# Expert layer of a two-layer decoder: attention woven into the projections by tile, outputs as f16 halves shared by three engines

**Profiler page.** How to read it: one execution, slowest core, us unless ns; L and a number is a source line. 1 busy time by engine, 2 the same in 40 slices (tenths; PEclk the granted TensorE clock), 3 DMA queues, 4 the chain that set the end, 5 groups by cost and what they waited for, 6 DMA issues and landing times.

```text
span 3621.7 us, 37801 instructions
## 1 busy us (share of the span) xinstructions
PE 2820.5 (78%) x11888; PEld 1621.8 (45%) x11888; DVE 2543.0 (70%) x5131; ACT 1227.2 (34%) x2158; POOL 492.9 (14%) x337
## 2 busy tenths in 40 slices
PE   3226989986989986989988889820059899898998
PEld 2013754443754443754446643310036456465554
DVE  6985688985688984688984870157756766766767
ACT  3313327744327733327733245442310101002001
POOL 2442001331001331001330000011200000000000
PEclk9557799997799997799997899965569999999999
DMA  4001000101000101000001000050000000000000
GB/s 146 0 0 42 1 0 15 25 10 46 1 0 15 24 10 46 1 0 15 24 10 45 1 7 24 18 113 0 11 20 1 0 13 1 12 1 1 12 1 12
DMA packets 57589, 65.81 MB, mean 18 GB/s; under 512 B 27723, under 2 KB 46656, under 8 KB 56768
## 3 DMA queue, kind: packets, MB, share of 16 engines
q1 hardware_dynamic: 57408, 63.51, 6.6%
HBM read 45.22 MB, written 9.88 MB: 15 GB/s over the span
## 4 chain that ended last, share of the span: by engine, by line
PE 59%; DVE 25%; issue 6%; ACT 3%; POOL 2%; DMA 2%; DVEq 1%; SPq 0%; ACTq 0%; POOLq 0%
PE psum L1599 14%; DVE arena L542 6%; PE psum L383 6%; PE psum L1675 6%; PE psum L931 3%; PE psum L786 3%; DVE arena L537 3%; PE psum L766 3%; PE psum L1045 3%; PE psum L949 2%; PE psum L1087 2%; PE psum L777 2%; PE psum L269 1%; PE psum L373 1%; PE psum L374 1%
## 5 line engine op out<-in xcount | busy, mean ns | idle before, releaser
L1599 PE MATMUL psum<-weights,arena 128*128 128x384 f16 x3072 | 508.5, 329 | 33.1 <-issue 17.5
L383 PE MATMUL psum<-arena,weights 128*128 128x512 f32 (+1 forms) x1024 | 523.0, 593 | 5.0 <-ACT arena L458 5.0
L458 ACT ACTIVATE arena<-psum,minus_scale 128x512 f32<-128x512 f32 x512 | 350.9, 686 | 216.6 <-PE psum L383 214.8
L1599 PEld LDWEIGHTS psum<-weights,arena 128*128 128x128 f16 x3072 | 302.2, 99 | 236.9 <-issue 42.1
L1869 DVE SCALAR_TENSOR_TENSOR arena<-psum,arena 128x384 f32<-128x384 f32 x480 | 294.6, 617 | 154.5 <-PE psum L1599 152.2
L597 POOL TENSOR_TENSOR arena<-arena 128x1024 f32<-128x1024 f32 x128 | 274.0, 2141 | 600.8 <-DVE arena L542 600.2
L542 DVE TENSOR_TENSOR_SCAN arena<-weights,arena 128x1026 f32<-128x1026 f32 x128 | 293.9, 2296 | 19.3 <-ACT weights L451 3.6
L275 ACT ACTIVATE z_both<-psum 128x512 f32<-128x512 f32 x96 | 55.3, 595 | 706.8 <-PE psum L269 706.6
L1933 DVE SCALAR_TENSOR_TENSOR x_all<-psum,arena,x_all 128x256 f32 (+1 forms) x512 | 217.1, 479 | 12.4 <-PE psum L1675 9.8
L1675 PE MATMUL psum<-weights,arena 128*128 (+1 forms) x512 | 220.8, 593 | 1.5 <-ACT arena L1727 1.5
L246 POOL TENSOR_SCALAR shifted<-mean_var 128x4 f32<-128x4 f32 x40 | 10.0, 250 | 1548.2 <-DVE mean_var L223 1547.8
(11 more groups left out here) (303 smaller groups left out, 4723.3 us busy)
## 6 DMA issues: line engine op xcount, KB each, us to landing
arena<-arena SPq DMA_DIRECT2D x64, 128.0 KB, 2.3
arena<-head_inv SPq DMA_DIRECT2D x32, 256.0 KB, 3.6
weights<-in_qkv SPq DMA_DIRECT2D x2, 3072.0 KB, 17.1
weights<-gate_upT_kept SPq DMA_DIRECT2D x4, 1408.0 KB, 6.0
x_all<-in_x SPq DMA_DIRECT2D x4, 1024.0 KB, 12.2
weights<-in_cWkv SPq DMA_DIRECT2D x4, 1024.0 KB, 10.4
out<-x_all SPq DMA_DIRECT2D x4, 1024.0 KB, 4.9
weights<-downT_kept SPq DMA_DIRECT2D x4, 640.0 KB, 7.0
```

Of the source, the lines that this page charges most:

```text
L383: pe.matmul(psum[0:rows, 3 + turn % 2, :], value_and_ones(kt, hd), expd[:, i % 2, :], start=kt == 0, stop=kt == NT - 1).then_inc(pv2_done, 1)
L458: a.activation(expd[:, i % 2, :], psum[:, i % 3, :], ACT.Exp, bias=minus_scale[:, :], scale=SCALE / QK ** 2).then_inc(exp_done, 1)
L1599: last = pe.matmul(psum[:, i % PROJ_BANKS, 0:W3], zT_parts[:, of_z, c, k * P:(k + 1) * P], w_parts[:, c, e, of_w, :], start=c == 0 and j == 0,
```

**Timings so far.**

| | us |
|---|---|
| median of 3 runs (lowest to highest) | 3624.26 (3619.46 to 3625.49) |
| the profiled execution | 3623.5 |
| its span, first to last instruction | 3621.7 |
| TensorE busy in the span | 2820.5 (78%) |
| VectorE busy | 2543.0 (70%) |
| ScalarE busy | 1227.2 (34%) |
| GpSimd busy | 492.9 (14%) |

**Computes.**

```python
# after scan mixer, cross attention, quantized feed-forward, cosine attention:
x = x + _L1_xattn_ref(ctx_1024, _layernorm(x))      # dynamic time warping of ctx rows onto positions
x = x + _L1_ffn_ref(_layernorm(x), ...)

def _L1_ffn_ref(hidden, sim_matrix, gates, q_proj, k_proj, v_proj, o_proj):
    rw = _gating(hidden, sim_matrix, gates)          # softmax over the active experts, [b, t, 16]
    q = einsum('btc,ech,bte->bth', hidden, q_proj, rw)     # k, v likewise
    scores = einsum('bqh,bkh->bqk', q, k) / sqrt(128)      # causal
    ao = einsum('bqk,bkh->bqh', softmax(scores), v)
    return einsum('bth,ehc,bte->btc', ao, o_proj, rw)
```

**Change tried.**

1. Output weights are split into f16 halves like the projection weights: four squares (`square_o`) in the forward search, a second scale, and eight splits of a pair of experts (`split_o` on ScalarE, a 512-wide subtract on GpSimd) in the last seven turns backwards. The ScalarE turns with them are written out instead of looped.
2. Projections run tile by tile, experts inside, in three banks instead of four. Tile k-1's attention is placed between tile k's experts: transposes of q and k after expert 1, scores after 3, transposed probabilities after 7, values after 9 and 11, output transpose after 13. The last tile's steps lie between the output units. Probabilities go in two halves through one bank.
3. An output unit is three f16 products of 512 columns (high x high, high x low, low x high). VectorE adds the units of even number to x; ScalarE scales those of odd number into SBUF, GpSimd sums them by pairs of tiles (`add_out_pool`, 28 adds a batch), and VectorE merges that sum into x (`merge`, four a batch, the last one in the next batch). Banks are 0, 1, 2 and 7 in turn.
4. The next batch's split of z (`high_act`, `low_dve`) moves in two parts between the outputs; its preparation stays among the projections, at other tiles and one bank at a time.
5. `next2`, `end_batch` and the clearing go; semaphores count on over the batches, and all four batches are written out. SP stores a batch when its four merges are counted.

```diff
                         keep(4 * i + k, k)
                     square_part(a, 2 * (i - plain), False)
                     square_part(a, 2 * (i - plain) + 1, False)
-            with a.Fori(end, WAVES // 4) as i:
+            a.wait_ge(weights2_in, 16)
+            for i in range(end, end + O_SUMS):
+                for k in range(4):
+                    keep(4 * i + k, k)
+                square_o(a, i - end)
+            with a.Fori(end + O_SUMS, WAVES // 4) as i:
                 for k in range(4):
                     keep(4 * i + k, k)
             a.wait_ge(w_root, 2)
...
                     keep_path(4 * i + k, k)
                 split_part(a, 2 * i, False)
                 split_part(a, 2 * i + 1, False)
-            with a.Fori(DC * E // 2, WAVES // 4) as i:
+            for i in range(DC * E // 2, WAVES // 4):
                 for k in range(4):
                     keep_path(4 * i + k, k)
+                for m in ((0, 1) if i == DC * E // 2 else (i - DC * E // 2 + 1,)):
+                    split_o(a, m)
...
+        def split_o(a, m):
+            i = DC * E + m
+            a.activation(o_pairs[:, m, :], o_pairs[:, m, :], ACT.Identity, scale=o_up).then_inc(w_scaled, 1)
+            a.wait_ge(w_scaled, i + 1)
+            a.wait_ge(w_low, i - 1)
+            a.activation(o_parts[:, m, 0, :], o_pairs[:, m, :], ACT.Copy).then_inc(w_high, 1)
+
...
+            for m in range(PAIRS):
+                i = DC * E + m
+                g.wait_ge(w_low, i)
+                g.wait_ge(w_high, i + 1)
+                g.tensor_tensor(o_parts[:, m, 1, :], o_pairs[:, m, :], o_parts[:, m, 0, :],
+                                ALU.subtract).then_inc(w_low, 1)
...
+        def o_unit(u):
+
+            g, m = divmod(u // 4, PAIRS // 2)
+            return g, 2 * m + u % 2, 2 * g + u // 2 % 2
+
...
-            def project(e, k):
-                i = NT * e + k
-                if i >= PROJ_BANKS:
-                    pe.wait_ge(proj_added, i - PROJ_BANKS + 1)
+            t0, p0, u0 = NT * b, PROJ * b, O_UNITS * b
+
+            def evicted(u, of=b):
+                if u % 2 == 0:
+                    pe.wait_ge(o_added, EACH * of + u // 2 + 1)
+                else:
+                    pe.wait_ge(o_taken, EACH * of + u // 2 + 1)
+
+            def project(n):
+                k, e = tile_and_expert(n)
+                if n >= PROJ_BANKS:
+                    pe.wait_ge(proj_added, p0 + n - PROJ_BANKS + 1)
+                elif b >= 1:
+                    evicted(O_UNITS - 4 + n, b - 1)
                 for c in range(DC):
...
+            def turn_qk(j):
+                pe.wait_ge(proj_added, p0 + E * (j + 1))
+                if t0 + j >= 1:
+                    pe.wait_ge(ao_low, t0 + j)
+                for i in range(2):
+                    last = pe.transpose(psum[:, SMALL, i * P:(i + 1) * P], qkv[:, j, i * HD:(i + 1) * HD], ident[:, :])
                 last.then_inc(et_psum, 1)
...
+            def project_out(u):
+                g, m, k = o_unit(u)
+                if m < 2:
+                    pe.wait_ge(ao_low, t0 + k + 1)
+                if u >= 4:
+                    evicted(u - 4)
+                elif u < 3:
+                    pe.wait_ge(proj_added, p0 + PROJ)
+                elif more:
+                    pe.wait_ge(g_ready, b + 2)
+                elif b >= 1:
+                    evicted(O_UNITS - 1, b - 1)
+                for j, (of_a, of_w) in enumerate(((0, 0), (0, 1), (1, 0))):
+                    last = pe.matmul(psum[:, O_BANKS[u % 4], :], ao_parts[:, of_a, k * P:(k + 1) * P],
+                                     o_parts[:, m, of_w, :], start=j == 0, stop=j == 2)
...
+
+            pe.wait_ge(z_split, DC * (b + 1))
+            for n in range(PROJ):
+                project(n)
+                k, e = tile_and_expert(n)
...
+                    if e == 1:
+                        turn_qk(k - 1)
+                    if e == 3:
+                        scores(k - 1)
+                    if e == 7:
+                        turn_probs(k - 1, 0)
+                    if e == 9:
+                        values(k - 1, 0)
+                        if k > 4:
+                            turn_probs(k - 1, 1)
+                    if e == 11 and k > 4:
+                        values(k - 1, 1)
+                    if e == 13:
+                        turn_output(k - 1)
...
+            def take_out(u):
+                g, m, k = o_unit(u)
+                bank, at = psum[:, O_BANKS[u % 4], :], slice((k % 2) * D, (k % 2 + 1) * D)
+                a.wait_ge(o_psum, O_UNITS * b + u + 1)
+                for h in range(2):
+                    i = ADDED * b + PER_GROUP * g + m - 2 + h
+                    if m == 1 and h == 0:
+                        if b >= 1:
+                            a.wait_ge(x_final, NT // 2 * (b - 1) + g + 1)
+                        dst = o_half[:, g, at]
+                    else:
+                        if i >= 4:
+                            a.wait_ge(o_pooled, i - 3)
+                        dst = o_kept_pairs[:, i % 4, at]
+                    last = a.activation(dst, bank[:, h * D:(h + 1) * D], ACT.Identity,
+                                        scale=router[:, k, 2 * m + h:2 * m + h + 1])
+                last.then_inc(o_taken, 1)
+
+            for n in range(PROJ):
+                k, e = tile_and_expert(n)
...
+        def add_out_pool(g, b):
+            for i in range(ADDED):
+                q, r_ = divmod(i, PER_GROUP)
+                n = ADDED * b + i
+                g.wait_ge(o_taken, EACH * b + 8 * q + 2 * ((r_ + 1) // 2) + 2)
+                if r_ >= 1:
+                    g.wait_ge(o_pooled, n)
+                g.tensor_tensor(o_half[:, q, :], o_half[:, q, :], o_kept_pairs[:, n % 4, :], ALU.add).then_inc(o_pooled, 1)
...
-            def add_expert(e, k):
-                v.wait_ge(proj_psum, NT * e + k + 1)
-                src = psum[:, (NT * e + k) % PROJ_BANKS, 0:3 * HD]
+            def add_expert(n):
+                k, e = tile_and_expert(n)
+                v.wait_ge(proj_psum, p0 + n + 1)
+                src = psum[:, n % PROJ_BANKS, 0:W3]
                 if e == 0:
                     step_ = v.tensor_scalar(qkv[:, k, :], src, router_w[:, k, 0:1], None, ALU.mult)
                 else:
-                    v.wait_ge(proj_added, NT * e + k - NT + 1)
+                    v.wait_ge(proj_added, p0 + n)
                     step_ = v.scalar_tensor_tensor(qkv[:, k, :], src, router_w[:, k, e:e + 1], qkv[:, k, :],
                                                    ALU.mult, ALU.add)
                 step_.then_inc(proj_added, 1)
...
-            def add_out(e, first):
-
-                def half(k, i):
-                    xk = x_all[:, b * NT + k, :]
-                    return v.scalar_tensor_tensor(xk, psum[:, k, i * D:(i + 1) * D],
-                                                  router[:, k, bass.ds(2 * e + i, 1)], xk, ALU.mult, ALU.add)
-
-                for k in range(NT + 1):
-                    if k < NT:
-                        v.wait_ge(o_psum, NT * e + k + 1)
-                        if not first:
-                            v.wait_ge(o_added, NT * e + k - NT + 1)
-                        own(half(k, 0))
-                    if k > 0:
-                        v.wait_ge(own.sem, own.base + own.k - (1 if k < NT else 0))
-                        half(k - 1, 1).then_inc(o_added, 1)
...
+            def add_out(u):
+                g, m, k = o_unit(u)
+                xk = x_all[:, b * NT + k, :]
+
+                def half(i):
+                    return v.scalar_tensor_tensor(xk, psum[:, O_BANKS[u % 4], i * D:(i + 1) * D],
+                                                  router[:, k, 2 * m + i:2 * m + i + 1], xk, ALU.mult, ALU.add)
+
+                v.wait_ge(o_psum, u0 + u + 1)
+                if m >= 2:
+                    v.wait_ge(o_added, EACH * b + u // 2 - 1)
+                do(half(0))
+                half(1).then_inc(o_added, 1)
+
+            def merge(of, g):
+                xk = x_all[:, of * NT + 2 * g:of * NT + 2 * g + 2, :]
+                v.wait_ge(o_added, EACH * of + PAIRS * (g + 1))
+                v.wait_ge(o_pooled, ADDED * of + PER_GROUP * (g + 1))
+                v.tensor_tensor(xk, xk, o_half[:, g, :].rearrange("p (k x) -> p k x", k=2), ALU.add).then_inc(x_final, 1)
...
+
+            for n in range(PROJ):
+                add_expert(n)
+                if b >= 1 and n == 4:
+                    merge(b - 1, NT // 2 - 1)
+                k, e = tile_and_expert(n)
+                if k >= 1:
+                    if e == 4:
+                        soft(k - 1)
+                    if e == 12:
+                        divide(k - 1)
+                    if e == 14:
+                        low_output(k - 1)
...
+            last_tile = NT - 1
+            for u in range(O_UNITS):
+                if u % 2 == 0:
+                    add_out(u)
+                if u == 6:
```

(36 more changed lines are left out.)

548 lines of the change are left out of this document (281 added, 267 removed).

**Forecast.** TensorE was taken as the bound in 190 of 239 us a batch. Three batches -80.8, the last -21.4, start -4, end +3.3 and search +6 sum to -96.9 us from 3623.5, giving 3527 us, range 3500 to 3568.

**After the run.** New time over old: 0.972, so faster.

The changed kernel takes 3520.9 us (median of four runs, 3519.8 to 3521.5); the kernel before, beside it, 3623.5 (3619.5 to 3625.5). The ratio is 0.972, with an interval of 0.970 to 0.974: 103 us faster. The forecast was 3527 us, with a range of 3500 to 3568. The profiled execution has a span of 3519.0 us against 3621.7.

What follows compares the result with a forecast made beforehand.

Steps and rivals of the forecast that it cites:

- start and search: Ahead of the batches: fourth projection unit starts earlier, -4 us; alignment search pays for squares and splits, +6 us.
- three batches with a successor: First three expert batches: each 209.6 us against 236.5, together -80.8 us.
- the end: After the last product: ScalarE's halves, two adds, a merge and the store make 10.1 us against 6.8, +3.3.
- Outputs: Output stage: 192 passes at 0.217 us make 41.6 us, 46.7 with last tile's attention; no evicting engine exceeds TensorE.
- Waits and attention: Inside a batch: attention work 25.5 us; waits 9 us, from 3.7 in attention, 4.5 in outputs, 1 between batches.
- Preparation: Next batch's alignment products, transposes and gate products stay among the projections: 8.7 us of TensorE work.
- The port: SBUF port shared by VectorE and GpSimd: output halves run free; each new search split costs 0.67 us, 5.3 in all.
- rival two: Output stage: the port holds output halves too, so the stage takes some 72 us instead of 51; 3611 us, chance 6%.
- Between batches: Batch borders: the 8.8 us meeting goes; 1 us charged for VectorE's last evictions and its copy of the router.
- One: Woven attention: late steps stop projections too, and all 13.5 us of old waits stay; 3565 us, chance 11%.
- Three: Output stage: clock falls to 1.2 GHz as four banks are handed round, doubling its 41.6 us; 3693 us, chance 5%.
- Four: Outputs and search: side jobs hide wholly and the search's splits fall into gaps; 3500 us, chance 8%.

Runs made afterwards that it cites:

- vector_adds_all: Changed kernel, but VectorE adds all 64 output units of a batch, with no ScalarE or GpSimd share and no merges: 3567.0 us, +46.1.
- late_turn: Changed kernel with the attention output's transpose one expert later (after 14 instead of 13), its copy and low half after 15: 3505.9 us, -15.0.
- split_later: Changed kernel with the output weights' splits moved from the search to the first batch's gate, without waiting for VectorE's adds: 3519.5 us, -1.4.
- meet: Changed kernel, but TensorE waits for VectorE's fourth merge before the next batch's first projection: 3542.1 us, +21.2.
- unwoven: Changed kernel with each batch's attention in a stage of its own between projections and outputs: 3591.6 us, +70.7.
- five_edits: Changed kernel with splits beside the first batch's projection adds, later output transpose, earlier scores, new bank order, shorter end: 3487.5 us, ratio 0.963 to the kernel before.

**Why the prediction was right, point by point.**

**The ledger.** From the fourth projection unit on (2689.7 before, 2693.0 after) the trace accounts for the whole difference of the spans, 102.7 us. The prediction put the unit at 2689.2 in the kernel before, from the mean distance of 32 passes; the first of these are slower than the later ones, and its nineteenth pass starts here:

```profile
2689.73 10.56 PE L1599 MATMUL psum<-weights,arena 128*128 128x384 f16 x64
```

| | forecast | measured |
|---|---|---|
| start and search | +2 | +3.3, of which 1.1 is drift from far ahead of the change |
| three batches with a successor | -80.8 | -27.4 -32.3 -25.9 = -85.6 |
| last batch | -21.4 | -23.6 |
| the end | +3.3 | +3.2 |

The batches before were 233.6 (from its fourth unit), 239.9 and 231.9 us; after, 206.2, 207.6 and 206.0. The forecast has the first three units in both of its first two lines, some 1.3 us counted twice (4.3 us before, 2.9 at full speed). Of the first line, the search's end came 7.3 us later, drift taken off (forecast 6), and from there to the fourth unit it took 5.2 us less (forecast 4). In the end two sizes offset each other: its terms add up to 9.85 and not 10.1, GpSimd's sums end 4.3 us after the last product where ScalarE and two adds were charged 3.35, and from the start of the store's issue it is 4.9 us to the end where 5.8 were charged.

**Outputs: right.** The passes of 512 columns are 0.217 apart (54 of them last 11.86 us, the last one 0.38), as taken by columns:

```profile
2887.51 11.86 PE L1727 MATMUL psum<-weights,arena 128*128 128x512 f16 x54 [0.21 <-DVE x_all L2060]
```

The stage is 49.5 and 48.3 us against 51. ScalarE's half takes 471 ns, the two of a unit 0.84 us, where 0.47 and 0.87 were taken; VectorE's unit 0.91 (in vector_adds_all) instead of 0.94; GpSimd's add 1.32 us instead of 1.2. None of the three is the bound.

**Waits and attention: two sizes off.** I charged 9 us a batch. The idle time shown is 4.7 us: 2.1 for the output transpose (forecast 2.3), 0.6 for late exponentials (1.4), 1.9 in the outputs (4.5), none between batches (1). But late_turn showed that a wait costs more than its idle time. With 0.2 us for each of some 14 waits a batch, an estimate from the one kind that was measured, the waits cost about 7.4 us. In the last batch, with 4.2 us of idle time, they cost about 7.0 by the same estimate, where I charged 6.5. What is left there for attention is 196.2 - 124.8 - 41.6 - 7.0 = 22.8 us, where I took 25.5. That came from a stage whose busy time was read at a granted clock of 0.91 and with waits in it; which of the two made it too long was not tried. The step that was mis-sized is the reading of idle time as the whole price of a wait, and of busy time as the whole price of work. In my sum, idle time set too high (9 for 4.7) more than made up for the missing price (7.4 by the estimate), so the near hit on the waits is luck; late_turn, where I expected idle time alone, won twice as much.

**Preparation: near.** A batch with a successor takes 10.6 us more than the last (206.8 less 196.2); I had 11.2, 8.7 of it work and 2.5 waits. The idle time differs by 1.0 (5.2 and 4.2), so the work is some 9.6: the one too low, the other too high.

**The port: right, at the wrong price in one place.** The output halves run free, 483 ns beside GpSimd and 480 without it, and rival two falls. In the search a turn with one new split takes 6.52 us (2614.25 to 2620.77, from subtract to subtract) against 5.54 without: 0.98, where I scaled the 384-wide row to 0.67.

```profile
2614.25 1.15 POOL L1508 TENSOR_TENSOR weights<-weights 128x512 f16<-128x512 f32 x1 [5.04 <-ACT weights L1487]
...
2620.77 1.15 POOL L1508 TENSOR_TENSOR weights<-weights 128x512 f16<-128x512 f32 x1 [5.37 <-ACT weights L1487]
```

The splits cost 7.1 us by the waits above, and not 5.3. The Trainium skill (SBUF — State Buffer, section "SBUF: two separate sides") says that the lock is held for a whole instruction; split_later agrees, since the gate's operations of 0.29 us there last up to 1.26, about one per subtract.

**Between batches: right in the size, incomplete in the cause.** No stretch without TensorE is left, and none of the 1 us that I charged shows as idle. The run meet puts 7.1 us on each border, 1.5 to 1.9 of it from the clock after the pause.

**Rivals.** One is out: the woven steps wait 2.7 us a batch in idle time, not 13.5. Three is out: the output stage runs at 1.00 while four banks go round. The Trainium skill (TensorE: Matmul & The Clock Gate, section "A second HAM failure mode: psum-queue depth-cycling") describes an oscillation there that no output stage of these runs shows. Its place was the attention stage: unwoven, that stage was granted 0.71 to 0.96. I had seen the sign of it in the earlier trace rows (3.70 us for 2.07) and priced it only as a danger of the change, while taking it away is part of the gain: the attention stages of the kernel before ran at 0.87 to 0.91, the stretches that replace them at 0.98 or more. Four is out for this kernel, since 4.7 us of idle time a batch and the search's 7.1 stayed; five_edits shows that most of it can be removed, by moving steps.

**What to carry to other kernels.**

A wait of a busy TensorE costs its idle time and the overlap lost on both sides of it, here 0.44 to 0.47 us for 0.26 shown; many short waits of the same step are worth one move of that step in the queue. Where two engines are equally full, lighten both or neither: halves alone won 4.7 us, the share alone 13.7, both 50.8. GpSimd is free beside VectorE where VectorE reads PSUM, and dear where it chains short operations on SBUF, so place its work by what stands beside it, and make the engine that feeds it wait for that moment.

**What the runs showed of the hardware that was not expected.**

- The granted clock of one and the same stage with some 23 short waits (92 in four stages, 53.6 us) varied from 0.71 to 0.96 within one execution; what decides it was not tried.
- A pause of 5.2 us is followed by slow passes: 108 in 19.2 to 19.6 us instead of 17.7.
- GpSimd's operation over 512 f32 columns took 1.15 us in the search, 1.32 in the mean of the outputs, and 1.43 in a run of six at the end (8.58 us).
